# Attention with four score banks, three single banks for maxima, q/k casts on GpSimd, and the products with V ahead of the second maxima pair

### What is the reference?

```python
h = _modulate(_layernorm(x), shift_msa, scale_msa)
qkv = h @ W_qkv + b_qkv
qkv = qkv.reshape(b, l, 3, H, D)                  # H = 16, D = 18
q, k, v = (qkv[:, :, 0], qkv[:, :, 1], qkv[:, :, 2])
scores = jnp.einsum('blhd,bmhd->bhlm', q * D ** (-0.5), k)
attn = jax.nn.softmax(scores, axis=-1)
o = jnp.einsum('bhlm,bmhd->blhd', attn, v).reshape(b, l, c)
x = x + gate_msa * (o @ W_proj + b_proj)
```

### What was edited?

The score ring gets a fourth bank. The maxima ring becomes three slots of one bank each, so that each head of a pair has a tile, a semaphore step and a reduction of 512 columns of its own. For batches 1 to 3, ACT writes only the fp32 form of a q/k tile, and GpSimd casts it to fp16 before it takes the low part; the wait for the stack DMAs of the batch before moves from ACT to GpSimd with it. On PE, the products with V of unit U - 1 come directly after unit U's second score pair, ahead of the second maxima pair, where they were last in the unit.

```diff
@@ -684,7 +684,7 @@
 K_DMAS, Q_DMAS = [6, 6, 6, 9], [6, 0, 6, 6]
 NSTK = len(K_DMAS)
 NLOW = NK + NQK
-NST = 3
+NST, NMX = 4, 3
 WEIGHTS_AT = {10: ((0, False), (1, False)), 11: ((0, True),), 12: ((2, False), (1, True)), 14: ((2, True),)}
 LAST_TILES = ("tok", 0), ("tok", 1), ("tok", 2), ("chan", 0), ("tok", 3), ("proj", 0), ("chan", 1), ("proj", 1), ("chan", 2), \
     ("proj", 2), ("chan", 3), ("proj", 3)
@@ -699,8 +699,8 @@
 
 def lead_of(prepared):
 
-    firsts = [("mx", p, t) for p in range(2) for t in range(NT)] + [("maxT",)]
-    values, rest = [("v", t) for t in range(NT)], [("mx", p, t) for p in range(2, LEAD) for t in range(NT)]
+    firsts = [("mx", p, t, par) for p in range(2) for t in range(NT) for par in range(2)] + [("maxT",)]
+    values, rest = [("v", t) for t in range(NT)], [("mx", p, t, par) for p in range(2, LEAD) for t in range(NT) for par in range(2)]
     return firsts + values + rest if prepared else values + firsts + rest
 
 
...
@@ -718,7 +718,8 @@
             bm, pm = pair_of_unit(b, U)
             for i in range(2):
                 if bm < B:
-                    yield "mx", bm, pm, 2 * (U % 2) + i
+                    for par in range(2):
+                        yield "mx", bm, pm, 2 * (U % 2) + i, par
                 if i == 0 and b + 1 < B and U in (8, 10, 12, 14):
                     yield "v", b + 1, (U - 8) // 2
                 if i == 0 and b > 0 and U in (7, 9, 11, 13):
@@ -849,7 +850,7 @@
         oP = sb("o_parts", [128, 2, XB], F16)
         y = sb("branch", [128, 2, C])
         st_slots = [ps(f"st{i}") for i in range(NST)]
-        mx_slots = [ps(f"mx{i}", (128, 1024)) for i in range(2)]
+        mx_slots = [ps(f"mx{i}") for i in range(NMX)]
         av = ps("av")
 
         MM, ST = places(max_ring(prepared)), places(score_ring(prepared))
@@ -963,7 +964,14 @@
                 if r < NK:
                     pool.wait_ge(s_str, ST["h", b, r] + 1)
                 else:
+                    if r == NK:
+                        for i in range(NSTK):
+                            pool.wait_ge(s_stk[i], stacked(i, b - 1))
+                            if b == 1 and Q_DMAS[i]:
+                                pool.wait_ge(s_q0[i], 16 * Q_DMAS[i])
                     pool.wait_ge(s_str, ST["qk", b, r - NK] + 1)
+                    M = HD_ROWS[r - NK]
+                    done(pool.tensor_copy(PT[0:M, 0, r - NK, :], v32[0:M, (NLOW * b + r) % 3, :]))
                 if r == 2:
                     pool.wait_ge(s_lo[b], 2)
                 low_part(pool, T, h_of(b), b, r).then_inc(s_lo[b], 1)
@@ -1071,14 +1079,9 @@
 
             def qk(b, c):
                 M, n = HD_ROWS[c], ST["qk", b, c]
-                if b > 0 and c == 0:
-                    for i in range(NSTK):
-                        act.wait_ge(s_stk[i], stacked(i, b - 1))
-                        if b == 1 and Q_DMAS[i]:
-                            act.wait_ge(s_q0[i], 16 * Q_DMAS[i])
                 taken(b, NK + c)
                 act.wait_ge(s_st, n + 1)
-                for to in (PT[0:M, 0, c, :], v32[0:M, (NLOW * b + NK + c) % 3, :]):
+                for to in (PT[0:M, 0, c, :],) * (b == 0) + (v32[0:M, (NLOW * b + NK + c) % 3, :],):
                     a = act.activation(to, st_slots[n % NST][0:M, :], ACT.Identity, bias=qkb[0:M, c:c + 1], scale=QK_SCALE / WS)
                 a.then_inc(s_str, 1)
 
@@ -1144,9 +1147,9 @@
 
             def max_slot(key):
                 n = MM[key]
-                if n >= 2:
-                    pe.wait_ge(s_mmr, n - 1)
-                return mx_slots[n % 2]
+                if n >= NMX:
+                    pe.wait_ge(s_mmr, n - NMX + 1)
+                return mx_slots[n % NMX]
 
             def score_slot(key):
                 n = ST[key]
@@ -1205,15 +1208,14 @@
                     pe.wait_ge(s_stk[i], stacked(i, b))
                     if b == 0 and Q_DMAS[i]:
                         pe.wait_ge(s_q0[i], 16 * Q_DMAS[i])
-                to = max_slot(("mx", b, p, t))
+                to = [max_slot(("mx", b, p, t, par)) for par in range(2)]
                 for par in range(2):
                     at0 = 64 * par
-                    mm = pe.matmul(to[:, par * 512:(par + 1) * 512], QS[at0:at0 + KS_ROWS, b % 2, p, t * 128:(t + 1) * 128],
-                                   KS[at0:at0 + KS_ROWS, b % 2, p, :], start=True, stop=True)
-                mm.then_inc(s_mm, 1)
+                    pe.matmul(to[par][:], QS[at0:at0 + KS_ROWS, b % 2, p, t * 128:(t + 1) * 128],
+                              KS[at0:at0 + KS_ROWS, b % 2, p, :], start=True, stop=True).then_inc(s_mm, 1)
 
             def transpose_maxima(b, g):
-                pe.wait_ge(s_mmr, gathered(("mx", b, 2 * g + 1, NT - 1)))
+                pe.wait_ge(s_mmr, gathered(("mx", b, 2 * g + 1, NT - 1, 1)))
                 pe.transpose(max_slot(("maxT", b, g))[0:16, 0:128], MX[:, (4 * b + g) % 2, :], ident[:]).then_inc(s_mm, 1)
 
             def scores(b, U, p):
@@ -1249,7 +1251,8 @@
                 pe.wait_ge(s_small, 16 * 6)
             for what in lead_of(prepared):
                 if what[0] == "mx":
-                    scores_for_max(0, *what[1:])
+                    if what[3] == 0:
+                        scores_for_max(0, *what[1:3])
                 elif what[0] == "v":
                     v_tile(0, what[1])
                     if what[1] == NT - 1:
@@ -1273,6 +1276,10 @@
                     if done and U in (7, 9, 11, 13):
                         by_token(b - 1, (U - 7) // 2)
                     scores(b, U, 1)
+                    if U > 0:
+                        weighted(b, U - 1)
+                    elif b > 0:
+                        weighted(b - 1, 15)
                     if more:
                         scores_for_max(bm, pm, 2 * (U % 2) + 1)
                     if U % 4 == 2 and (U < 14 or nxt):
@@ -1281,10 +1288,6 @@
                         by_channel(b - 1, (U - 8) // 2)
                     if done and U in (9, 11, 13, 15):
                         proj_tile(b - 1, (U - 9) // 2)
-                    if U > 0:
-                        weighted(b, U - 1)
-                    elif b > 0:
-                        weighted(b - 1, 15)
                     if b + 2 <= B and U == 15:
                         h_chunk(b + 2, 0)
             weighted(B - 1, 15)
...
@@ -1419,7 +1421,8 @@
                 dve.wait_ge(s_small, 16 * 6)
             for what in lead_of(prepared):
                 if what[0] == "mx":
-                    take_max(0, *what[1:])
+                    if what[3] == 0:
+                        take_max(0, *what[1:3])
                 elif what[0] == "v":
                     v_rows(0, what[1])
                 else:
```

More of the change, by code:

```diff
@@ L710, in max_ring @@
         if what[0] == "mx":
-            yield "mx", 0, what[1], what[2]
+            yield ("mx", 0, *what[1:])
         elif what[0] == "v":
@@ L1317, in take_max @@
             def take_max(b, p, t):
[L1318 to L1323, removed]
+                for par in range(2):
+                    n, at0 = MM["mx", b, p, t, par], 8 * par + 4 * (p % 2) + t
+                    dve.wait_ge(s_mm, n + 1)
+                    dve.tensor_reduce(MX[:, (4 * b + p // 2) % 2, at0:at0 + 1], mx_slots[n % NMX][:], AX_X, ALU.max,
+                                      negate=True).then_inc(s_mmr, 1)
             def maxima_row(b, g):
@@ L1329, in maxima_row @@
                 dve.wait_ge(s_mm, n + 1)
-                dve.tensor_scalar(MT[:, k % 2, :], mx_slots[n % 2][0:16, 0:128], 1.0 / ROW_ONE, None, ALU.mult).then_inc(s_mmr, 1)
+                dve.tensor_scalar(MT[:, k % 2, :], mx_slots[n % NMX][0:16, 0:128], 1.0 / ROW_ONE, None, ALU.mult).then_inc(s_mmr, 1)
             def v_rows(b, t):
@@ L1338, in v_rows @@
                 dve.wait_ge(s_mm, n + 1)
-                dve.scalar_tensor_tensor(V[:, b % 2, t, :, 0:D], mx_slots[n % 2][:, 0:C].rearrange("p (h d) -> p h d", d=D), 1.0 / WS,
+                dve.scalar_tensor_tensor(V[:, b % 2, t, :, 0:D], mx_slots[n % NMX][:, 0:C].rearrange("p (h d) -> p h d", d=D), 1.0 / WS,
                                          bv[:].rearrange("p (h d) -> p h d", d=D), ALU.mult, ALU.add).then_inc(s_mmr, 1)
@@ L1344, in o_rows @@
                 n = MM["tok", b, t]
-                o = mx_slots[n % 2][:, 0:512].rearrange("p (h e) -> p h e", e=32)
+                o = mx_slots[n % NMX][:, 0:512].rearrange("p (h e) -> p h e", e=32)
                 if b == B - 1 and t >= 2:
@@ L1364, in branch @@
                 dve.wait_ge(s_mm, n + 1)
-                dve.scalar_tensor_tensor(y[:, t % 2, :], mx_slots[n % 2][:, 0:C], 1.0 / WS, bp[:], ALU.mult, ALU.add).then_inc(s_mmr, 1)
+                dve.scalar_tensor_tensor(y[:, t % 2, :], mx_slots[n % NMX][:, 0:C], 1.0 / WS, bp[:], ALU.mult, ALU.add).then_inc(s_mmr, 1)
             def low(r):
```

### Where does the old version spend its time?

How to read it: one execution, slowest core, us unless ns; L and a number is a source line. 1 busy time by engine, 2 the same in 40 slices (tenths; PEclk the granted TensorE clock), 3 DMA queues, 4 the chain that set the end, 5 groups by cost and what they waited for, 6 DMA issues and landing times. The chain is left out here.

```text
span 1910.2 us, 28438 instructions
## 1 busy us (share of the span) xinstructions
PE 1658.2 (87%) x10090; PEld 801.8 (42%) x10090; DVE 1184.6 (62%) x2541; ACT 1036.8 (54%) x1950; POOL 461.5 (24%) x770
## 2 busy tenths in 40 slices
PE   7799967788887996888877999999999688887898
PEld 2335624223223663323323566666666322332465
DVE  4566644677675674667775664554444677677565
ACT  1311103577775663676775555555546377767553
POOL 2111131334434014324434000000002333444100
PEclk9999998799999998899999999999999799999999
DMA  5130002211101103001102101020100211010000
GB/s 145 41 77 1 1 1 62 55 29 38 32 8 36 46 1 88 23 24 31 38 1 84 36 1 62 1 62 1 35 1 14 75 38 28 16 35 1 29 26 25
DMA packets 43390, 64.49 MB, mean 34 GB/s; under 512 B 12921, under 2 KB 30977, under 8 KB 43251
## 3 DMA queue, kind: packets, MB, share of 16 engines
q1 hardware_dynamic: 38450, 59.82, 11.6%
q0 software_dynamic: 4800, 2.87, 0.6%
HBM read 38.76 MB, written 2.39 MB: 22 GB/s over the span
## 5 line engine op out<-in xcount | busy, mean ns | idle before, releaser
L1321 DVE TENSOR_REDUCE a_minus_max<-a_mx 128x2 f32<-128x1024 f32 x384 | 466.9, 1224 | 183.8 <-PE a_mx L1211 179.1
L1092 ACT ACTIVATE a_exp_scores<-a_st 128x512 f32<-128x512 f32 x768 | 417.2, 598 | 150.9 <-PE a_st L1228 138.9
L1911 DVE TENSOR_TENSOR m_hidden_parts<-m_hidden,m_hidden_parts 128x512 f16<-128x512 f32 x216 | 148.7, 690 | 294.5 <-ACT m_hidden L1724 294.3
L1724 ACT ACTIVATE m_hidden_parts<-m_hidden,mlp_b 128x512 f16<-128x512 f32 x216 | 148.2, 686 | 196.7 <-PE m_hidden L81 196.6
L1785 PE MATMUL m_out<-m_w_even,m_hidden_parts 128*128 128x288 f16 x1728 | 232.1, 286 | 0.0
L81 PE MATMUL m_hidden<-h_mlp_parts,w_parts 128*128 128x512 f16 x864 | 216.3, 387 | 8.2 <-PEq L821 8.2
L1228 PE MATMUL a_st<-q_stack,k_stack 55*128 55x512 f16 x768 | 152.4, 389 | 74.3 <-ACT a_exp_scores L1092 72.4
L1240 PE MATMUL a_av<-a_exp_scores,a_v_with_ones 128*32 128x512 f32 x1536 | 206.6, 612 | 2.5 <-ACT a_o_T L1099 2.5
L1211 PE MATMUL a_mx<-k_stack,q_stack 54*128 54x512 f16 x768 | 156.5, 402 | 50.7 <-DVE a_minus_max L1321 32.3
L1785 PEld LDWEIGHTS m_out<-m_w_even,m_hidden_parts 128*128 128x128 f16 x1728 | 169.0, 98 | 64.8 <-issue 0.6
L1228 PEld LDWEIGHTS a_st<-q_stack,k_stack 55*128 55x128 f16 x768 | 41.8, 93 | 292.8 <-ACT a_exp_scores L1092 195.3
(11 more groups left out here) (300 smaller groups left out, 2447.3 us busy)
## 6 DMA issues: line engine op xcount, KB each, us to landing
k_stack<-qk_parts SPq DMA_DIRECT2D x252, 36.0 KB
raw_weights<-in_w SPq DMA_DIRECT2D x6, 1152.0 KB, 5.7
q_stack<-qk_parts SPq DMA_DIRECT2D x108, 54.0 KB
ada_weights<-in_ada_w SPq DMA_DIRECT2D x2, 1944.0 KB, 15.2
raw_weights<-in_w SPq DMA_DIRECT2D x3, 1296.0 KB, 6.4
m_w_raw<-in_w SPq DMA_DIRECT2D x3, 1296.0 KB, 6.5
raw_weights<-in_qkv_w SPq DMA_DIRECT2D x3, 864.0 KB, 5.1
raw_weights<-in_w SPq DMA_DIRECT2D x18, 144.0 KB, 6.1
```

What stands on the lines that cost most here:

```text
L1092: act.activation(E[:, U % 2, hd, :], st_slots[n % NST][:], ACT.Exp, scale=float(D) ** -0.5 / ROW_ONE).then_inc(s_str, 1)
L1321: dve.tensor_reduce(MX[:, (4 * b + p // 2) % 2, :].rearrange("p (i j) -> p i j", i=2)[:, :, at0:at0 + 1].squeeze(2), mx_slots[MM[key] % 2] ...
L1724: a = act.activation(to, hb[f % 3][:], ACT.Gelu_apprx_tanh, bias=b1[:, n, f:f + 1], scale=1.0 / WS)
L1911: dve.tensor_tensor(Hs[:, 1, f % 3, :], g32[:, F % 2, :], Hs[:, 0, f % 3, :], ALU.subtract).then_inc(s_hs, 1)
```

### How fast was the old version?

| | before |
|---|---|
| median of 3 runs | 1907.71 us (1907.57 to 1908.97) |
| the profiled execution: own time, span | 1911.91 us, 1910.2 us |
| PE busy, instructions | 1658.2 us (87%), 10090 |
| PEld busy | 801.8 us (42%) |
| DVE busy, instructions | 1184.6 us (62%), 2541 |
| ACT busy, instructions | 1036.8 us (54%), 1950 |
| POOL busy, instructions | 461.5 us (24%), 770 |
| granted TensorE clock, 400 to 600 us | 1.00 |

### What was predicted before the run?

In attention, no single engine but PE's fixed order was taken to set the time, with PE standing still where a bank is unread. The sum was 1908 - 75 + 11 + 36 = 1880 us, range 1848 to 1914.

### Did it help?

The kernel now needs 2.2% more time.

The changed kernel takes 1951.47 us (median of 4 runs, 1949.83 to 1958.79) where the kernel before takes 1907.64 us: 1.0216 times as long, 95% interval 1.0189 to 1.0244. It became slower by 44 us. The profiled execution took 1958.79 us, the longest of the four, with a span of 1957.1 us.

What follows compares the result with a forecast made beforehand.

Steps and rivals of the forecast that it cites:

- the wait for the exponentials: Before score pairs PE waits 72.4 us for ACT; the fourth score bank and dropped q/k reading should remove most.
- the 32.3 us wait for DVE ahead of maxima pairs: Before maxima pairs PE waits for a DVE reduction; 1.06 us of early product with V should remove most of it.
- 75 of the 104.7 us of both waits: Of PE's waits in attention for ACT before score pairs and DVE before maxima pairs, 75 us were expected back.
- a reduction of 512 columns takes 0.69 us: Estimate for DVE's split maxima reductions, placed between 0.45 us for 288 columns and 1.23 us for 1024.
- DVE 55 us more in all: Two 512-column reductions instead of one of 1024 cost DVE 0.15 us more per pair, over 384 pairs.
- The charge of 11 us: Part of DVE's extra 55 us for split reductions charged to the time, as DVE has room in most units.
- the later row of maxima costs 36 us: Moved product delays the maxima's path to the q rows by 1.06 us in 48 groups, 51 us; slack leaves 36.
- GpSimd's casts cost nothing: GpSimd's extra q/k casts run in units in which it mostly waits, so they were charged nothing.
- The way named for the other side: Maxima row late in every group, 75 us, and half of DVE's 55 us: about 1935 us; chance of slower 0.15.

### Why was the prediction wrong?

The forecast was 1880 us, 1.4% faster, with 1848 to 1914 us as range; the kernel took 1951.47 us, 2.2% slower. The main cause is the place of the product with V. With that product alone put back at the end of the unit, and the rest of the change left as it was, the kernel took 1904.8 us, 0.9942 of the kernel before against 1.0216. That is 2.7%, or 52 us. The new place costs in two ways:

- It costs even where banks suffice. With three score and four maxima banks the early product still costs 1.9% (0.9800 to 0.9994, 37 us), and moved alone in the kernel before it costs 1.7% (1.0168). Most of this lies in the units ahead of a new row of maxima, whose last maxima pair now comes a product later.
- The product no longer stands between the second maxima pair of a unit and the first pair of the next. With three single banks, a pair and a half, PE must wait there for DVE. This is the other 0.8%, about 15 us, uncertain by about half of it.

The second cause is the three maxima banks. With one bank moved back from scores to maxima the kernel took 1913.7 us (0.9994), with the product as early as the change puts it; with the product late as well it took 1875.7 us (0.9800). The product can also stay early with three maxima banks if the first maxima pair moves behind the unit's other tile, so that the pairs stand apart: 1905.4 us, 0.9945.

- That the fourth score bank and the dropped ACT reading remove most of the wait for the exponentials: right for the bank. The wait fell from 72.4 to 10.5 us. With the casts back on ACT it is 10.5 us too, and with three score banks and four maxima banks 50.2 us, so the bank did it, and the dropped reading added nothing to it.
- That the early product removes most of the 32.3 us wait for DVE ahead of maxima pairs, so that 75 of the 104.7 us of both waits come back: this is the step that failed. The wait for DVE became 114.9 us, and both waits together 125.4 us. The early product shortened the wait for DVE nowhere: moved alone in the kernel before it raised it from 32.3 to 45.7 us, with four single maxima banks from 26.3 to 31.7 us, with three from 80.8 to 114.9 us. The prediction counted what the product covers in its new place and not what it covers in the old one. With three banks and the product late, about 1.06 us of product and a score pair lie between the second maxima pair and the next unit's first; with it early, the score pair alone, 0.2 us, while DVE takes 0.69 us for the bank that must come free. The prediction also took the three banks as room enough, without following the ring: three in place of four single banks raise the wait by 54.5 us with the product late (26.3 to 80.8) and by 83.2 us with it early (31.7 to 114.9). The Trainium skill, "Perfetto Trace Analysis", section Optimization Strategy, says that a gap that repeats on the engine that should be saturated can mean too few buffers for the next tile. The trace agrees: the 0.65 us before a maxima pair repeats in q/k units and is gone with four maxima banks. Its section Matmul Optimizations advises using all eight PSUM banks; both splits of this case use all eight, and which ring has the spare one decides 1.4% with the product late and 2.2% with it early.
- That a reduction of 512 columns takes 0.69 us, and DVE 55 us more in all: the first is right, it took 0.685 us. The second is too large: two in a row overlap and took 1.29 us, not 1.37 us, where one of 1024 columns took 1.22 us, and DVE's busy time in them rose by 24.5 us (466.9 to 491.4). The charge of 11 us wasn't measured by itself; the kernel with the split reductions, GpSimd's casts, four maxima banks and the product late took 1875.7 us, 2.0% less than before, so it is well covered by the rest.
- That the later row of maxima costs 36 us: right in kind and about in size. With three score and four maxima banks the early product costs 37 us in all. Of these, 28 us lie in the pairs of units ahead of each new row, which are longer by 9.5 us per layer, summed over the four batches; that the row is what makes them longer is read from the timelines, and no run moved the row alone. PE's wait for ACT's copy of a finished group of products, which the early product meets sooner, rises from 2.5 to 13.4 us as well.
- That GpSimd's casts cost nothing: right. With them back on ACT the changed kernel took 1952.6 us, 1.0189 against 1.0216, and the intervals overlap.
- The way named for the other side, a late row of maxima in every group and half of DVE's 55 us, came to about 1935 us. The late row is part of what happened. DVE's extra time is not what turned the sign, as the kernel with the product late has all of it and is faster than before. The lack of maxima banks was not in it. So its time comes near the measured one in part by luck.

What stays open is how the 2.0% gain of the kernel with the product late and four maxima banks splits between the casts and the four single banks: neither was run there alone. The unit times of a batch point to both, 4.25 to 3.72 us in a q/k unit, and 33.8 to 31.4 us over units 8 to 15, in which single tiles stand in the ring.

### What carries over to other kernels?

When an instruction moves in an in-order engine's stream, look at the place that it leaves as well as at the one that it goes to: whatever waited beside it there has lost its cover. Write the ring of buffers out with the distance in time between an element and the one that reuses its slot, at the tightest spot and not on average, and count a single tile as a whole slot. Put a spare bank where the wait stands after the reordering, not where it stood before.

### What did the runs show of the hardware?

- DVE's reduction took 685 ns for 512 and 1224 ns for 1024 columns, which makes an estimated 1.05 ns a column and 146 ns fixed (2 x 685 - 1224). Two of 512 columns in a row took 1.29 us and not 1.37 us, so about 0.08 us of the second is hidden behind the first. The Trainium skill, "Perfetto Trace Analysis", Optimizing Scalar/DVE Operations, has about 125 ns of data-access overhead per instruction for DVE on PSUM. The fixed part measured here is near that, and a little more.
- PE's busy time rose by 19.9 us within attention (624.8 to 644.7 us) although it runs the same matmuls, and where the early product is the one difference it rose as well, by 14.6 us with four maxima banks (1647.3 to 1661.9 us in all). A pair right behind another pair starts 0.22 us after it though each is recorded with 0.39 us, so part of the difference may be less overlap between neighbours, each wait of PE's ending one such overlap; this was read from the timelines, not tried. Busy time of PE is in any case no measure of its work here.
